# Six weight slots instead of four through an expert stage, and its shared units spread over four experts

**Profile.** The page is one execution under the profiler, slowest core; times in us unless marked ns, Lnnn a source line. Parts: engine busy times, 40 slices in busy tenths (PEclk is TensorE's granted clock), DMA queues, the critical chain, the costliest instruction groups (busy, mean ns, idle before and its releaser), DMA issues.

```text
span 2765.1 us, 34121 instructions
## 1 busy us (share of the span) xinstructions
PE 2176.6 (79%) x14544; PEld 1294.6 (47%) x14544; DVE 523.3 (19%) x875; ACT 532.6 (19%) x935; POOL 289.1 (10%) x382
## 2 busy tenths in 40 slices
PE   9999999997685655666955665656669999999967
PEld 5843575345562222223622222222456777777743
DVE  6047402762640000000000000000520000000021
ACT  1079414961310000000000000000211111111100
POOL 1147402740100000000000000000100000000000
PEclk9999999998797787878988778787769999999979
DMA  6510022002029999999899999999303777777713
GB/s 183 154 69 1 35 103 103 1 1 103 1 81 420 427 420 416 419 426 397 332 421 417 411 425 386 424 396 422 128 35 143 293 284 288 290 281 294 286 62 148
DMA packets 80314, 686.22 MB, mean 248 GB/s; under 512 B 42953, under 2 KB 42953, under 8 KB 43346
## 3 DMA queue, kind: packets, MB, share of 16 engines
q1 hardware_dynamic: 80210, 684.67, 61.7%
HBM read 683.86 MB, written 0.79 MB: 248 GB/s over the span
## 4 chain that ended last, share of the span: by engine, by line
PE 54%; DMA 26%; ACT 9%; DVE 6%; issue 5%; SPq 1%; POOL 0%; DVEq 0%; POOLq 0%; ACTq 0%
DMA ring<-in_weights 26%; PE ps L1069 9%; PE ps L1047 9%; PE ps L518 7%; PE ps L885 5%; ACT ps L1269 5%; PE ps L896 4%; PE ps L826 2%; PE ps L653 2%; ACT gate_in L1244 2%; PE ps L667 1%; PE ps L633 1%; PE ps L530 1%; PE ps L562 1%; PE ps L836 1%
## 5 line engine op out<-in xcount | busy, mean ns | idle before, releaser
L885 PE MATMUL ps<-ring,scratch 128*32 128x256 f32 x4608 | 373.8, 473 | 281.4 <-DMA ring<-in_weights 278.0
L885 PEld LDWEIGHTS ps<-ring,scratch 128*32 128x32 f32 x4608 | 161.3, 132 | 492.6 <-DMA ring<-in_weights 348.4
L1069 PEld LDWEIGHTS ps<-scratch,ring 128*128 128x128 f32 x2304 | 286.1, 192 | 50.1 <-issue 1.6
L1069 PE MATMUL ps<-scratch,ring 128*128 (+1 forms) x2304 | 286.9, 275 | 0.8 <-issue 0.8
L1047 PE MATMUL ps<-ring,scratch 128*128 128x384 f32 x768 | 278.2, 486 | 0.0
L1543 DVE TENSOR_TENSOR scratch<-ps,qTs 128x1024 f32<-128x1024 f32 x192 | 231.2, 1223 | 204.8 <-ACT ps L1269 202.8
L896 PE MATMUL ps<-ring,scratch 128*32 128x384 f32 x1536 | 188.7, 621 | 35.2 <-ACT scratch L1353 35.2
L1666 DVE TENSOR_TENSOR scratch<-scratch,ps 128x128 f32<-128x128 f32 x96 | 27.6, 288 | 977.4 <-ACT scratch L1351 977.4
L1269 ACT ACTIVATE ps<-ps,bgr 128x1024 f32<-128x1024 f32 x192 | 204.8, 1083 | 30.4 <-PE ps L653 28.8
L653 PE MATMUL ps<-sel,gate_in 64*128 64x512 f32 x768 | 199.4, 624 | 10.8 <-DVE scratch L1543 9.8
L1351 ACT ACTIVATE scratch<-ps 128x128 f32<-128x128 f32 x96 | 26.6, 277 | 817.0 <-PE ps L885 817.0
(11 more groups left out here) (257 smaller groups left out, 1947.1 us busy)
## 6 DMA issues: line engine op xcount, KB each, us to landing
ring<-in_weights SPq DMA_DIRECT2D x288, 2304.0 KB, 10.6
qTs<-in_qT SPq DMA_DIRECT2D x32, 96.0 KB, 3.1
x<-in_x SPq DMA_DIRECT2D x1, 768.0 KB, 4.7
out<-x SPq DMA_DIRECT2D x1, 768.0 KB, 3.3
sm<-in_small SPq DMA_DIRECT2D x1, 347.0 KB, 5.3
bgr<-in_small SPq DMA_DIRECT2D x16, 0.8 KB
scratch<-in_edges SPq DMA_DIRECT2D x1, 51.0 KB, 1.9
b2r<-in_rows SPq DMA_DIRECT2D x1, 24.0 KB
```

The source lines that it names most:

```text
L885: last = mm(ps[32 * j:32 * j + 32, 0, 0:2 * P], xe[par][:, 3 * part + kk, :], ring[:, u % RING, b:b + 2 * P], start=part == 0 and kk == 0, ...
L1069: last = mm(ps[:, F % 2, 0:CAP2], unit2(U)[:, b:b + P], xsel2[:, k, bass.ds(i * CAP2, CAP2)], start=k == 0, stop=k == KD - 1)
```

**Old kernel.**

| what | value |
|---|---|
| time, median of 3 (lowest to highest) | 2760.07 us (2759.48 to 2764.86) |
| profiled execution: its time, its span | 2766.64 us, 2765.1 us |
| granted TensorE clock, mean over the span | 0.888 |
| TensorE matmuls busy | 2176.6 us (79%) |
| VectorE, ScalarE, GpSimd busy | 523.3, 532.6, 289.1 us |
| weights and inputs read | 683.86 MB, mean 248 GB/s |
| DMA weight loads in the chain that ended last | 26% of the span |

**Computes.**

```python
h = relu(rgcn(x, W_rel1, W_root1)); h = gate(h, query)   # gate: sigmoid, tanh
h = relu(rgcn(h, W_rel2, W_root2)); x = x + gate(h, query)
x = x + layernorm(x) @ sign(weight).T
x = x + gat(layernorm(x))
# 16 experts, F = 3072, with a shared expert of F = 1536; in float32
x = x + sum_e(pick_e.T @ (silu(xe @ Wg[e].T) * (xe @ Wu[e].T)) @ Wd[e].T) \
      + (silu(xn @ Ws_g.T) * (xn @ Ws_u.T)) @ Ws_d.T
x = x + gat(layernorm(x))
x = x + top2_of_8_experts(layernorm(x))                   # the second router is here
x = x + gcn(layernorm(x));  x = x + top1_of_8_experts(layernorm(x))
```

**Change tried.** From the first shared unit to the second router's unit, units go round six slots: two new ones at the head of memory that the two gates of the first layer used (`gate_in`, `qiT`, `sel`, now together with `adj` in one tile `late`), then the four of the ring. Before the two new slots are first loaded, SyncE waits for the last read of the second gate. Behind the second router the ring has four slots again. The four later shared units now come one each behind the first group of experts 6, 7, 8 and 9. Some constants and work tiles move to other addresses (`iota`, `jk`), some semaphores are merged, and the buffer for overflowing experts is the new slot 0.

```diff
-MIX = E1 // 2 - 1
 SH_UNITS = (SH_FT - SH_EARLY) // 2
+MIX = E1 // 2 - 2
+MIXED = range(MIX, MIX + SH_UNITS)
...
 def pair_unit(e, g):
-    return U_E1 + 2 * (e * GROUPS + g) + (min(g, SH_UNITS) if e == MIX else SH_UNITS if e > MIX else 0)
+    return U_E1 + 2 * (e * GROUPS + g) + min(max(e - MIX + (g > 0), 0), SH_UNITS)

 def shared_unit(f):
-    return U_SH + f // 2 if f < SH_EARLY else pair_unit(MIX, (f - SH_EARLY) // 2) + 2
+    return U_SH + f // 2 if f < SH_EARLY else pair_unit(MIX + (f - SH_EARLY) // 2, 0) + 2
...
+SPARE = SH_EARLY // 2
+WIDE = RING + SPARE
+EARLY_TURNS = U_SH // RING
+WIDE_TURNS = (U_E2 - U_SH) // WIDE
...
+def place(u):
+    if u < U_SH:
+        return u % RING, u // RING
+    if u < U_E2:
+        turn, at = divmod(u - U_SH, WIDE)
+        return (RING + at, turn) if at < SPARE else (at - SPARE, EARLY_TURNS + turn)
+    turn, at = divmod(u - U_E2, RING)
+    return at, EARLY_TURNS + WIDE_TURNS + turn
...
-        adj = sb("adj", [P, NH, REL * N])
-        gate_in = sb("gate_in", [P, 2 * NH * 2 * LA * P + 2 * NH * D])
+        late = sb("late", [P, 2 * UW + 512 + 2048])
-        qiT = sb("qiT", [P, KD, N])
-        sel = sb("sel", [P, 2, LQ, NB])
...
+        gate_in = late[:, 0:7168]
+        qiT = view(late, 7168, KD, N)
+        sel = view(late, 8704, 2, LQ, NB)
+        adj = view(late, 9728, NH, REL * N)
+        gflat = late[:, 9728:9728 + 2048]
+        spare = [late[:, p * UW:(p + 1) * UW] for p in range(SPARE)]
...
         def unit(u):
-            return ring[:, u % RING, :]
+            return slot_tile(place(u)[0])
+        def slot_tile(s):
+            return ring[:, s, :] if s < RING else spare[s - RING]
...
-            with sp.Fori(1, rounds) as r:
+            with sp.Fori(1, EARLY_TURNS) as r:
                 for s in range(RING):
                     sp.wait_ge(sem(f"slot{s}_used"), r)
                     sp.dma_start(ring[:, s, :], weights[bass.ds(r * RING + s, 1)].rearrange("o p n -> (o p) n")
                                  ).then_inc(sem(f"slot{s}_full"), 16)
+            unit_done(sp, U_GT2 + 2)
+            sp.wait_ge(sem("tanh_ready"), 2)
+            for u in range(U_SH, U_SH + WIDE):
+                slot, turn = place(u)
+                if turn:
+                    sp.wait_ge(sem(f"slot{slot}_used"), turn)
+                sp.dma_start(slot_tile(slot), weights[u]).then_inc(sem(f"slot{slot}_full"), 16)
+            with sp.Fori(1, WIDE_TURNS) as r:
+                for at in range(WIDE):
+                    slot, turn = place(U_SH + at)
+                    sp.wait_ge(sem(f"slot{slot}_used"), r + turn)
+                    sp.dma_start(slot_tile(slot),
+                                 weights[bass.ds(r * WIDE + (U_SH + at), 1)].rearrange("o p n -> (o p) n")
+                                 ).then_inc(sem(f"slot{slot}_full"), 16)
...
                     for gi in range(GROUPS):
                         group(par, gi)
-                        if mixed and par and gi < SH_UNITS:
+                        if mixed and gi == 0:
                             pe.wait_ge(sem("pwe_ready"), e + 1)
-                            f = SH_EARLY + 2 * gi
+                            f = SH_EARLY + 2 * (e - MIX)
...
-            experts1(MIX // 2, 0, True)
-            with pe.Fori(MIX // 2 + 1, E1 // 2) as i:
+            for i in range(MIX // 2, (MIX + SH_UNITS) // 2):
+                experts1(i, 0, True)
+            with pe.Fori((MIX + SH_UNITS) // 2, E1 // 2) as i:
                 experts1(i, SH_UNITS)
```

More of the change, by code:

```diff
@@ L82, in pair_unit @@
 def pair_unit(e, g):
-    return U_E1 + 2 * (e * GROUPS + g) + (min(g, SH_UNITS) if e == MIX else SH_UNITS if e > MIX else 0)
+    return U_E1 + 2 * (e * GROUPS + g) + min(max(e - MIX + (g > 0), 0), SH_UNITS)
 def shared_unit(f):
-    return U_SH + f // 2 if f < SH_EARLY else pair_unit(MIX, (f - SH_EARLY) // 2) + 2
+    return U_SH + f // 2 if f < SH_EARLY else pair_unit(MIX + (f - SH_EARLY) // 2, 0) + 2
[3 more added lines that the diff above has]
+WIDE_TURNS = (U_E2 - U_SH) // WIDE
+assert U_SH % RING == 0 and U_E2 - U_SH == WIDE * WIDE_TURNS + 1
+def place(u):
[6 more added lines that the diff above has]
+    return at, EARLY_TURNS + WIDE_TURNS + turn
 SMALL = {}
@@ L150, in build @@
         qTs = sb("qTs", [P, KD, B * L])
-        gate_in = sb("gate_in", [P, 2 * NH * 2 * LA * P + 2 * NH * D])
+        late = sb("late", [P, 2 * UW + 512 + 2048])
         hT = sb("hT", [P, KD, N])
-        qiT = sb("qiT", [P, KD, N])
-        iota = sb("iota", [P, REL * N])
-        sel = sb("sel", [P, 2, LQ, NB])
+        iota = sb("iota", [P, CAP2])
         stack = sb("stack", [P, NB])
@@ L200, in build @@
         qflat = qTs[:, :, :].rearrange("p a b -> p (a b)")
-        gflat = gate_in[:, 0:3072]
+        gate_in = late[:, 0:7168]
[3 more added lines that the diff above has]
+        gflat = late[:, 9728:9728 + 2048]
+        OVW, ovw_turn = place(U_R2)[0], place(U_R2)[1] + 1
+        spare = [late[:, p * UW:(p + 1) * UW] for p in range(SPARE)]
+        iota_all = scratch[:, 6144:6144 + REL * N]
         cT = view(scratch, 3584, NH, N)
@@ L355, in _ @@
                         [:, :, a * LQ:(a + 1) * LQ]).then_inc(sem("late_in"), 16)
-            rounds, rest = divmod(UNITS, RING)
-            with sp.Fori(1, rounds) as r:
+            with sp.Fori(1, EARLY_TURNS) as r:
                 for s in range(RING):
@@ L362, in _ @@
                                  ).then_inc(sem(f"slot{s}_full"), 16)
+            unit_done(sp, U_GT2 + 2)
+            sp.wait_ge(sem("tanh_ready"), 2)
+            for u in range(U_SH, U_SH + WIDE):
+                slot, turn = place(u)
+                if turn:
[8 more added lines that the diff above has]
+                                 ).then_inc(sem(f"slot{slot}_full"), 16)
+            slot, turn = place(U_R2)
+            sp.wait_ge(sem(f"slot{slot}_used"), turn)
+            sp.dma_start(slot_tile(slot), weights[U_R2]).then_inc(sem(f"slot{slot}_full"), 16)
+            rounds, rest = divmod(UNITS - U_E2, RING)
+            with sp.Fori(0, rounds) as r:
+                for s in range(RING):
+                    sp.wait_ge(sem(f"slot{s}_used"), r + place(U_E2)[1])
+                    sp.dma_start(ring[:, s, :],
+                                 weights[bass.ds(r * RING + (U_E2 + s), 1)].rearrange("o p n -> (o p) n")
+                                 ).then_inc(sem(f"slot{s}_full"), 16)
             for s in range(rest):
-                sp.wait_ge(sem(f"slot{s}_used"), rounds)
-                sp.dma_start(ring[:, s, :], weights[rounds * RING + s]).then_inc(sem(f"slot{s}_full"), 16)
+                slot, turn = place(U_E2 + rounds * RING + s)
+                sp.wait_ge(sem(f"slot{slot}_used"), turn)
+                sp.dma_start(slot_tile(slot), weights[U_E2 + rounds * RING + s]).then_inc(sem(f"slot{slot}_full"), 16)
             sp.wait_ge(sem("result"), 1)
@@ L372, in _ @@
         def _(g):
-            g.iota(iota[:, :], [[1, REL * N]], base=0, channel_multiplier=0,
+            g.iota(iota_all, [[1, REL * N]], base=0, channel_multiplier=0,
+                   allow_small_or_imprecise_dtypes=True).then_inc(sem("consts_set"), 1)
+            g.iota(iota[:, :], [[1, CAP2]], base=0, channel_multiplier=0,
                    allow_small_or_imprecise_dtypes=True).then_inc(sem("consts_set"), 1)
@@ L387, in _ @@
                             pattern=[[1, P]], channel_multiplier=-1).then_inc(sem("low_tri_set"), 1)
-            g.memset(stack[:, :], 0.0).then_inc(sem("stack_set"), 1)
+            g.memset(stack[:, :], 0.0).then_inc(sem("pool_set"), 1)
             for q in range(4):
-                g.wait_ge(sem("stack_set"), q + 1)
+                g.wait_ge(sem("pool_set"), 3 + q + 1)
                 g.affine_select(out=stack[:, :], in_=stack[:, :], compare_op=ALU.not_equal, fill=1.0, base=-NB * q,
[L394 to L397, removed]
+                                pattern=[[-1, NB]], channel_multiplier=1).then_inc(sem("pool_set"), 1)
+            g.wait_ge(sem("pool_set"), 3 + 5)
+            g.tensor_tensor(ramp[:, :], stack[:, 0:LQ], stack[:, LQ:NB], ALU.add).then_inc(sem("pool_set"), 1)
+            g.wait_ge(sem("pool_set"), 3 + 6)
             for q in range(4):
@@ L400, in _ @@
                 g.tensor_copy(sel[pr, q % 2, :, :], stack[pr, :].unsqueeze(1).to_broadcast([NB, LQ, NB])
-                              ).then_inc(sem("stack_set"), 1)
+                              ).then_inc(sem("pool_set"), 1)
                 g.tensor_copy(sel[pr, 1 - q % 2, :, :], ramp[pr, :].unsqueeze(2).to_broadcast([NB, LQ, NB])
-                              ).then_inc(sem("stack_set"), 1)
+                              ).then_inc(sem("pool_set"), 1)
             g.wait_ge(sem("qg_ready"), 2 * NH)
@@ L450, in _ @@
             g.wait_ge(sem("ln_Tv"), 4)
-            g.memset(lt, 1.0).then_inc(sem("lt_set"), 1)
-            g.wait_ge(sem("lt_set"), 1)
+            g.memset(lt, 1.0).then_inc(sem("pool_set"), 1)
```

(100 more changed lines are left out.)

5 lines of the change are left out of this document (1 added, 4 removed).

**Effect.** The kernel now needs 1.5% less time.

The changed kernel takes 2713.07 us (median of 4 runs, 2703.72 to 2718.32) where the kernel before takes 2759.78 us (4 runs, 2750.89 to 2764.86): a ratio of 0.9846 with a 95% interval of 0.9813 to 0.9878, so 1.2 to 1.9% faster.

A forecast was written before the change was run, and what follows sets the result against it. The prediction took weight transfers to bound the expert stage, so only idle DMA time could be won: 2760 - 11 (start) - 17 (expert 7) - 4 (two other stretches) = 2728 us, 8 in 10 between 2719 and 2742.

The forecast's parts named there:

- The stage of the sixteen experts ends with its weight transfers: Expert stage: TensorE is not the limit; it ends when 196 units have been moved, 5.56 us each.
- Two more units lie ready when the first expert starts: Start of the expert stage: six units instead of four lie ready, so two leave the stream, 11 us.
- Expert 7 loses 17 us in its four rounds: Expert 7: four rounds with shared units outlast their DMA; one shared unit per expert and six slots save 17 us.
- Two dips of unknown cause: Two other stretches of the expert stage lose 10 us in all, cause unknown; 4 counted as hidden by the deeper ring.
- In an ordinary stretch the DMA engines are busy throughout at 424 GB/s: Ordinary stretches of the expert stage: DMA already busy throughout, so only idle DMA time can be won.
- The strongest way to the other side: First shared products: six loads (33 us) exposed after the second gate, 2761 or about 2775 us; chance of slower 0.03.

**Why the prediction had the right direction and too small a size.**

The main cause of the gain is that six units of weights, not four, may be loaded or in flight ahead of TensorE in a stage that ends with its transfers, so that the stream of weights is refilled in time. With only SyncE's waiting distance put back from six units to four, everything else of the change in place, the kernel took 2771.57 us against 2754.30 us of the kernel before beside it (ratio 1.0067, 1.0031 to 1.0102): the whole gain went. With six slots and the shared units left in expert 7 it took 2711.49 us (ratio 0.9825), the same as the whole change within the measurement.

*The stage of the sixteen experts ends with its weight transfers, so what counts is DMA time.* Right. TensorE's expert products wait 234.4 us for weights even after the change, and their busy time and clock in the stretch from 890 to 1190 us are the same in both profiles (179.9 us, 0.81).

*Two more units lie ready when the first expert starts, 11 us.* Right as far as the trace shows: TensorE runs three groups of two units before its first wait for weights instead of two, and two units are 2 x 5.5 us of stream. It wasn't tried by itself.

The other terms can be read from the rates of the stretches (length, TensorE busy, clock, DMA share, GB/s). The kernel before, first expert 7, where the four shared units came one behind the other, then two dips, then the rest of the stage:

```profile
1290.00:1390.00 100.00, 88.24 (x591) 0.98 0.84 341
1660.00:1690.00 30.00, 17.10 (x156) 0.83 0.81 332
1805.00:1835.00 30.00, 14.76 (x156) 0.83 0.85 352
```

```profile
830.00:1290.00 460.00, 278.61 (x2734) 0.80 1.00 422
1390.00:1660.00 270.00, 163.50 (x1604) 0.80 1.00 419
1690.00:1805.00 115.00, 69.07 (x668) 0.81 1.00 425
1835.00:1945.00 110.00, 68.68 (x638) 0.75 1.01 425
```

The changed kernel, the dips and then the rest, expert 7 included:

```profile
1615.00:1640.00 25.00, 13.44 (x140) 0.80 0.98 410
1750.00:1775.00 25.00, 13.34 (x159) 0.80 1.00 415
```

```profile
830.00:1615.00 785.00, 517.00 (x4861) 0.83 1.01 428
1640.00:1750.00 110.00, 68.78 (x675) 0.80 1.01 428
1775.00:1885.00 110.00, 66.99 (x639) 0.78 1.01 428
```

*Expert 7 loses 17 us in its four rounds, and spreading the shared units, with six slots, saves them.* A little too small: 100 x (1 - 341/428) = 20 us came. The forecast had 19 us by the work and 16 by the DMA share and took a value between; the share was the poorer guide. The credit went in part to the wrong half of the change. Spreading with four slots gave 2767.93 us against 2766.01 us of the kernel before. With six slots and no spreading only 8 us were lost, in the last two rounds (364 and 325 GB/s). So the slots hide about 12 of the 20 us by themselves, and spreading the rest, which is too little for the times to show.

*Two dips of unknown cause lose 10 us, of which the deeper ring hides 4.* Undersized. Waits of TensorE by what ended them, in the expert stage (us in total, times, longest): the kernel before,

```profile
PE ps L905 <- issue: 10.4, 2, 5.2
PE ps L885 <- issue: 3.3, 2, 1.9
```

and the changed kernel:

```profile
PE ps L942 <- issue: 10.7, 2, 5.4
PE ps L962 <- issue: 8.2, 2, 4.1
```

TensorE stands at two places, where one pass of the last loop over the experts ends and the next begins, and no semaphore of the profile ends the wait. After the change it stands even longer, 18.9 us in all in place of 13.7, and yet the stream hardly notices: before, it fell to 332 and 352 GB/s over 30 us each (12 us lost), after it to 410 and 415 over 25 us each (2 us lost). Some 10 us were won, not 4. What the stall is wasn't tried. The Trainium skill says in Runtime: NRT & Kernel Launch, section "Instruction fetch mechanics", that a taken branch to a target outside the fetched window makes the engine wait until that code has been fetched by DMA. The trace of the kernel before agrees: at each of the two places four packets of 16 KB on an instruction queue started within 12 us (from 1666.3 and from 1805.9 us), where otherwise one comes in about 20 us, and at the turns of the loops at 951, 1087 and 1536 us none came and TensorE didn't stand. That TensorE waited for these packets is read from their times alone.

*In an ordinary stretch the DMA engines are busy throughout at 424 GB/s, and only idle DMA time can be won.* This is the step that failed, and the largest term of the miss: it put the ordinary stretches at nothing. The share of 1.01 was read as a full stream. It wasn't: outside expert 7 and the dips the stage moved 422 GB/s before and 428 after (421.6 and 428.4 before rounding), with a share of 1.00 to 1.01 both times. Over 955 us that is 955 x (1 - 421.6/428.4) = 15 us. A group of matmuls frees its two slots together; when that comes late, the next loads reach the DMA engines only as the queued ones run out. With four units ahead some 4% of the packets took over 0.75 us, 1.0 us on average where the median is 0.69; with six it was 4 of 8140. In the kernel before, 221 such packets followed the 18 refills that were issued with 2.5 to 4.0 us of loads left in the queue, and 7 the 13 that came earlier. A stretched packet counts as busy, so the share stayed at 1.00. A short queue as such is not the cause: with at most two transfers in flight and six slots the rate stayed at 429 GB/s and the time at 2712.89 us (ratio 0.9841).

The Trainium skill, DMA: Bandwidth & Descriptors, section "Specifications", lists a fabric ceiling of 435 GB/s. The 429 GB/s that five or six units ahead reach alike from 890 to 1190 us lies close under it. A stretch at 424 still had a gap to be asked about.

*The strongest way to the other side was that the first shared units, which now wait for the second gate, would come late, for 2761 us or, without the other gains, about 2775.* It didn't happen: the first shared product starts at 761.80 us (767.63 before) without a wait for a transfer. The second figure was also added up wrongly: 2761 us and the 32 us of the three gains are 2793.

Put together: 11 at the start, 20 in expert 7, 10 in the dips and 15 of rate make 56 us, against the 55 us by which the stage shrank in the two profiles. The forecast had 32 = 11 + 17 + 4. The medians differ by 47 us and the ratio stands for 42 (34 to 52, from the interval), so how much of each term a typical run wins is known only roughly: executions of the kernel before scatter from 2736.3 to 2774.5 us over all chips used.

**What to carry to other kernels.**

Where a stage ends with its transfers, compare the GB/s of a stretch with the best stretch any kernel of the family shows, and not the DMA share with 1: here a stream that was refilled late showed a share of 1.00 at 420 GB/s, where 429 was possible. Size a ring by the longest time for which the reader frees nothing (here 16 us for a shared unit, and 7 to 9 us at the turn of a loop), in units of the transfer time of one slot (5.5 us). Here a fifth unit ahead bought the rate of the ordinary stretches (429 GB/s instead of 420), and the sixth the rare stalls (426 GB/s instead of 415 over the 300 us with two of them). Moving the hard work about was no substitute for that depth: with four slots it gained nothing.

**What the runs showed of the hardware that was not expected.**

One core's 16 DMA engines kept up 429 GB/s over 300 us with two transfers of 2304 KB in flight, the same as with four to five (issue to landing 10.8 and 24 us). The DMA share was 1.00 at 420 GB/s and 1.01 at 429 GB/s. In the kernel before, the packets that took 1.0 us on average instead of 0.69 us came nearly all behind refills issued with 2.5 to 4.0 us of loads left in the queue, so a refill can come late while the queue still holds work. TensorE stood for some 7 to 9 us in two parts at the turn of a loop with no semaphore to wait for, while four packets of instructions came in a row, and in each of the three kernels with four units ahead this stopped the weight stream in turn: 341 GB/s between 1800 and 1850 us in the changed kernel with its waiting distance put back to four.
